# Two layers of graph attention on eight cores: a group of score products two steps later, a row load behind fewer casts, a broadcast one step sooner

**Profile.** How to read it: one execution, slowest core, us unless ns; L and a number is a source line. 1 busy time by engine, 2 the same in 40 slices (tenths; PEclk the granted TensorE clock), 3 DMA queues, 4 the chain that set the end, 5 groups by cost and what they waited for, 6 DMA issues and landing times.

```text
span 598.3 us, 12959 instructions; the slowest of 8 cores (593.9 to 598.6 us)
## 1 busy us (share of the span) xinstructions
PE 567.5 (95%) x5049; PEld 187.1 (31%) x5049; DVE 538.1 (90%) x820; ACT 465.6 (78%) x1021; POOL 100.8 (17%) x110
## 2 busy tenths in 40 slices
PE   4599999989999998989998999999999999999997
PEld 3334433223333332222222223333222233232224
DVE  7799896999999999999998899695899998989937
ACT  3789978977887669757779985985988879898813
POOL 0000000000000000000432433232434323333400
PEclk9899999999999998999999999999999999999999
DMA  8899999999999944000003000000000000000000
GB/s 241 290 345 341 346 335 345 344 323 345 341 338 342 337 173 141 2 1 2 2 1 141 2 2 1 2 1 2 2 1 1 2 1 2 2 1 2 2 2 12
DMA packets 11301, 76.48 MB, mean 128 GB/s; under 512 B 2073, under 2 KB 2073, under 8 KB 2658
## 3 DMA queue, kind: packets, MB, share of 16 engines
q1 hardware_dynamic: 11234, 75.59, 37.3%
HBM read 75.31 MB, written 0.28 MB: 126 GB/s over the span
## 4 chain that ended last, share of the span: by engine, by line
PE 44%; DMA 21%; ACT 16%; DVE 11%; issue 7%; ACTq 0%; DVEq 0%; SPq 0%
PE ps L1665 27%; DMA raw<-in_adj 19%; PE ps L1677 13%; ACT pos L416 6%; DVE T L1103 4%; ACT Ws L712 3%; DVE T0s L1103 2%; DVE T L962 2%; PE ps L1715 1%; DMA R<-row_scores 1%; ACT R L673 1%; ACT M L697 1%; ACT bt L509 1%; ACT Mt L684 1%; DMA x_h<-in_x 1%
## 5 line engine op out<-in xcount | busy, mean ns | idle before, releaser
L962 DVE SCALAR_TENSOR_TENSOR T<-r,th,pos 128x1024 f32<-128x1024 f32 x128 | 158.3, 1278 | 11.4 <-ACT pos L416 7.0
L416 ACT ACTIVATE pos<-raw 128x2048 bf16<-128x2048 int32 x64 | 121.3, 1906 | 33.2 <-DMA raw<-in_adj 33.1
L1103 DVE SCALAR_TENSOR_TENSOR T<-R,th,ps 128x512 f32<-128x512 f32 x182 | 121.6, 740 | 13.4 <-ACT ps L692 13.2
L712 ACT ACTIVATE Ws<-h,bt 128x64 f32<-128x64 f32 x512 | 128.8, 337 | 4.3 <-PE ps L1677 3.7
L1460 PE MATMUL ps<-T,wh 128*32 128x512 f32 x1024 | 119.9, 601 | 5.5 <-DVE T L962 5.5
L1665 PE MATMUL ps<-T,Ws 128*32 128x512 f32 x1088 | 122.9, 592 | 0.0
L395 POOL TENSOR_SCALAR T0s<-R,th 128x512 f32<-128x512 f32 x13 | 11.7, 898 | 334.0 <-PE ps L1665 290.8
L1665 PE MATMUL ps<-T0s,Ws 128*32 128x512 f32 x544 | 63.6, 607 | 4.5 <-ACT Ws L712 2.0
L1469 PE MATMUL ps<-T,d0e 128*32 128x512 f32 x512 | 64.4, 603 | 2.0 <-DVE T L962 2.0
L1103 DVE SCALAR_TENSOR_TENSOR T0s<-R,th,ps 128x512 f32<-128x512 f32 x91 | 62.2, 740 | 4.3 <-issue 2.0
L1677 PE MATMUL ps<-T,dz 128*2 128x512 f32 x544 | 63.5, 592 | 1.8 <-issue 1.8
(11 more groups left out here) (238 smaller groups left out, 488.6 us busy)
## 6 DMA issues: line engine op xcount, KB each, us to landing
raw<-in_adj SPq DMA_DIRECT2D x64, 1024.0 KB, 19.2
R<-row_scores SPq DMA_DIRECT2D x3, 2048.0 KB, 8.8
x_h<-in_x SPq DMA_DIRECT2D x2, 512.0 KB, 5.1
A0s<-in_qkv SPq DMA_DIRECT2D x1, 390.0 KB
bt<-in_a SPq DMA_DIRECT2D x1, 256.0 KB
row_scores<-A0s SPq DMA_DIRECT2D x1, 144.0 KB
bt<-in_Pw SPq DMA_DIRECT2D x1, 128.0 KB
out<-res SPq DMA_DIRECT2D x1, 128.0 KB, 2.2
```

What stands on the lines that cost most here:

```text
L416: nc.scalar.activation(pos[:, u // 2 % PN, :, u % 2 * CH:(u % 2 + 1) * CH], raw[:, u % RS, :, :], ACT.Relu)\
L712: w = nc.scalar.activation(Ws[:, u, h, :], h0[:, jt, :], ACT.Copy, scale=dd[:, jt, S * H + h:S * H + h + 1])
L962: nc.vector.scalar_tensor_tensor(out=T0[:, num % TS, :], in0=r0[:, p % 2, :], scalar=th0[:, jt:jt + 1], in1=pos[:, (p * NG1 + jt // UJ) % ...
L1103: p = nc.vector.scalar_tensor_tensor(out=T[u][:, h, :], in0=R[g % 2][:, h, :], scalar=th[:, jt, S * H + h:S * H + h + 1], in1=M[:, num % U ...
```

**Timings so far.**

| what | value |
| --- | --- |
| time, median of 3 runs (lowest to highest) | 600.1 us (599.93 to 600.27) |
| the profiled execution: its own time; span of its slowest core, 7 | 600.57 us; 598.6 us |
| spans of the eight cores | 593.9 to 598.6 us |
| busy on core 7: PE, DVE, ACT | 567.5 us, 538.1 us, 465.6 us |
| DMA share, 100 to 200 us; 200 to 220 us; 220 to 240 us | 1.00; 0.67; 0.48 |
| PE's granted clock, 140 to 160 us; 160 to 220 us; 220 to 240 us | 0.91; 1.00; 0.91 |
| ACT's wait for the first tables' bias (`bmnE`, DVE), once | 3.6 us |
| load of `R` from `row_scores`: issue to landing, at 215.7 us | 9.34 us |

**Task.**

```python
def L0(h, adj):                                   # 4096 nodes, 64 features, adjacency 4096 x 4096
    Wh = h @ W
    e = leaky(Wh @ a_src [:, None] + Wh @ a_dst [None, :], 0.2)
    return elu(softmax(where(adj > 0, e, NEG_BIG), axis=1) @ Wh)

def L1(h, edges):                                 # 8 edge classes, 8 heads
    Q, K, V = h @ Qw + Qb, h @ Kw + Kb, h @ Vw + Vb
    S1 = einsum('id,kdh->ikh', Q, A1); S2 = einsum('jd,kdh->jkh', K, A2)
    # edges is clipped to at most class 7; below 0 there is no edge class
    e = leaky(S1[i, edges[i, j]] + S2[j, edges[i, j]], 0.2), 0 where edges < 0
    return einsum('ijh,jhd->ihd', softmax(e, axis=1), V) @ Pw + Pb

h = relu(layernorm(x)); x = x + L0(h, adj)
h = relu(layernorm(x)); x = x + L1(h, adj)
```

**Modification.** Three places. In pass 2 the second group of scores, `t_scores(1)`, is issued by PE after `jq` 7 and not after `jq` 5 (pass 3 stays). SP's load of `R0` waits for cast 59 (`last_under_rows` is 58, the last load that lands in slot 1 or 2 of `raw`) and not for cast 64. The product that broadcasts the early maximum stands after `jq` 11 of the last pass and not 12, and DVE takes it up after tile 27 and not 28.

```diff
+            rows_lo, rows_hi = 2 * H * CH * 4, 3 * H * CH * 4
+            raw_lo, slot = PN * UJ * CH2 * 2, UJ * CH * 4
+            last_under_rows = max(u for u in range(NU1) if raw_lo + u % RS * slot < rows_hi
+                                  and raw_lo + (u % RS + 1) * slot > rows_lo)
...
-            sp.wait_ge(cast_done, NU1 - 1 + 1)
+            sp.wait_ge(cast_done, last_under_rows + 1)
             load_rows(0, 0)
             sp.wait_ge(t0_made, NP * NT)
...
-                    if p == NP - 1 and jt == 28:
+                    if p == NP - 1 and jt == 27:
                         dve.wait_ge(bmE_ps, 1)
                         link(nc.vector.tensor_copy(bmxE[:, :], ps[:, 5, P:P + H]))
...
                     if p > 1 and jq == 2:
                         t_scores(2 * (p - 2))
-                    if p > 1 and jq == 5:
+                    if p > 1 and jq == (7 if p == 2 else 5):
                         t_scores(2 * (p - 2) + 1)
...
-                    if p == NP - 1 and jq == 12:
+                    if p == NP - 1 and jq == 11:
                         pe.wait_ge(bmE_rep, 1)
                         nc.tensor.matmul(ps[:, 5, P:P + H], bmrepE[:, :], identF[0:H, 0:H], start=True, stop=True)\
                             .then_inc(bmE_ps, 1)
```

**Forecast.** PE and DVE were taken to set the pace in layer 0, with DVE carrying the chain from 240 to 300 us; only DVE's gain counted, 600.1 - 2.7 = 597.4 us, range 595.3 to 599.2 us.

**After the run.** Run time stayed within half a per cent, down by 0.26%.

The kernel takes 599.1 us at the median where the kernel before took 600.66 us beside it; the ratio is 0.9974, 95% interval 0.9966 to 0.9981, so 1.6 us (0.26%) are gained. The profiled execution took 599.14 us; its slowest core is now core 5.

What follows compares the result with a forecast made beforehand.

Steps and rivals of the forecast that it cites:

- 600.1 - 2.7: Whole kernel: base time of 600.1 us less DVE's gain of 2.7 us, giving 597.4 us.
- PE gains 3.3 us by the scores' move: Pass 2, PE: 2.02 us idle for the bank ACT evicts late, plus 1.3 us of slower products, are saved.
- DVE gains 2 to 2.7 us, and DVE's gain reaches the end: Layer 0, DVE: its 2.09 us wait in pass 3 and short slot waits go; DVE carries the chain from 240 us.
- DVE's gain eaten by some other wait: Pass 3: a milder case in which DVE's gain is lost, no change; within 0.2% had chance 0.14.
- The row load can start 11 us sooner and lands at 219 to 222 us: DMA queue behind the last raw loads: row load starts some 11 us sooner, landing at 219 to 222, not 225.1 us.
- ACT's wait for `R` goes, and so does most of PE's wait of 2.01 us at layer 1's start: Earlier row load and broadcast: ACT's 2.04 us wait goes, with most of PE's 2.01 us and its slow products.
- The last cast ends 4.3 us before DVE needs it, so the casts don't eat the gain: End of layer 0: last cast ends at 215.7 us, 4.3 us before DVE's tile 28, so casts cost nothing.
- the way to a slower kernel that the prediction feared: Row load among last raw loads delays the last cast; DVE waits 5 us at tile 28, 602.4 us; slower 0.06.

**Why the direction was right and the size and the reason were not.**

The main cause of the measured 1.6 us is that SP issues the first row load sooner, and not a faster pace of PE or DVE. ACT's first exponentials of layer 1 read `R`, the row scores replicated to all partitions, and can't start before this load has landed; after that 7.9 us of ACT work and 365.3 us of the rest follow on every core where DVE isn't late. The change lets the load be issued about 1.4 us before the end of the last cast, where it was issued after it before, and in the mean over the cores the first exponential on `R` starts at 221.7 us for 223.2, 1.5 us sooner. With this wait alone changed the kernel kept 0.2% of the 0.26% (ratio 0.998, 0.9971 to 0.9988); with only the scores and the broadcast moved it gained nothing that can be measured (ratio 1.0003, 0.9995 to 1.0012). The prediction had the direction right, but its sum, 600.1 - 2.7, held DVE's gain alone and nothing for the row load, which is the part that paid; its base of 600.1 us was also 0.6 us below the 600.66 us that the kernel before took beside the change.

- "PE gains 3.3 us by the scores' move." The stall did go (the scores start without a wait, and the sixteen products behind them take 1.93 us for 3.23). The size was read from the slowest core alone, which had the longest stall: 2.02 us, where the eight cores had 0, 0, 0.92, 0.92, 1.11, 1.23, 1.68 and 2.02 us. On core 0, with 0.92 us of idle time, the products behind it took 1.92 us and nothing was lost to the clock.
- "DVE gains 2 to 2.7 us, and DVE's gain reaches the end." This is the step that failed. On core 7 DVE did end layer 0 2.8 us sooner; over the cores it was 0.6 us in the mean. The wait of 2.09 us for PE's sums in pass 3, which most of this gain was read from, was core 7's alone: the other seven cores had 0.19 to 0.86 us there. And what DVE gained didn't reach the end: that DVE is busy without a break from 240 us on doesn't say that its own pace sets when that stretch starts. Before, ACT waited 2.04 us for `R` on core 7 and 1.41 to 3.87 us on the others, so what DVE gained ran into that wait. With the scores and the broadcast moved alone it grew from 2.8 to 4.8 us in the mean. The prediction had a case of this kind, DVE's gain eaten by some other wait, but looked for it in pass 3 and not at layer 1's start.
- "The row load can start 11 us sooner and lands at 219 to 222 us." It started 1.9 us sooner on core 7 and landed there at 222.5 us, on others at 219.8 to 223.8. The casts alone would have allowed nearly 16 us, since the 59th ends at 200 us in the trace of before; but the wait for casts was only one of two: SP also waits for the store of the row scores, and the store, queued behind the raw loads at 194.3 us on core 7 and 194.8 us on core 5, lands 19.5 and 20.4 us later. With the cast wait shortened to 4.6 us, 14.2 us of waiting for the store took its place. When the store was queued ahead of the last five raw loads as well, the kernel fell to 597.8 us, close to the predicted 597.4: that is another kernel, and the nearness is chance.
- "ACT's wait for `R` goes, and so does most of PE's wait of 2.01 us at layer 1's start." ACT's wait on core 7 grew to 3.57 us, as the tables came 4.1 us sooner and `R` only 2.6. PE's wait stayed at 2.03 us: PE's second group of weights stands on ACT behind four more exponentials and two evictions, so where `R` comes late it follows 7.9 us after `R`, however soon or late that is.
- "The last cast ends 4.3 us before DVE needs it, so the casts don't eat the gain." They didn't. With the store and the row load queued sooner the last cast ended 1.4 us later in the mean, and 0.95 us of slack was left on the core with the latest cast. So the way to a slower kernel that the prediction feared, a row load that delays the last cast, is real in kind, but didn't reach DVE.

How much of the 1.6 us is due to the moves isn't settled: the kernels with and without them (0.9974 and 0.998) have overlapping intervals. The moves can count only on a core where DVE ends layer 0 late enough against the landing of `R`. With the row load's wait changed alone, that was so on the slowest core, which had a stall of 2.34 us in pass 2, and DVE's lateness cost it 0.5 us there. With the store queued sooner it was so on every core, and there the kernel with the moves took 597.8 us and the one without them 599.3 us.

**What to carry to other kernels.**

Before a wait is shortened, list every wait that stands between the engine's queue and the issue, and ask what each will end at once the first is gone: here a store's landing was hidden behind a wait for casts that ended only 1.4 us later. A small store that a later load depends on is worth trying ahead of the bulk loads of its queue, as soon as its data is there. And a stall that differs from core to core is to be read on all cores. The slowest core is the one that happened to be the slowest in that execution, and what it could gain isn't what the time gains, since the end is the latest of several times that lie within a microsecond or two.

**What the runs showed of the hardware.**

- A DMA's time from issue to landing depended above all on what stood ahead of it in its queue. The store of 144 KB took 19.5 us on core 7 and 20.4 us on core 5, behind six or seven raw loads of 1 MB, each of which took about 20 us itself; the 2 MB row load took 8.6 us on core 5 when it was issued after the store had landed (7.4 to 9.9 us over the cores of the four kernels with the late store), and 21.0 us on core 4 when it was issued at 200.9 us behind raw loads (20.3 to 22.1 us over the cores of the two with the store queued sooner). The Trainium skill, "DMA: Bandwidth & Descriptors", section "Queues, rings and completion order", says that each DMA engine takes the descriptors of a ring in the ring's order, with a DMA's completion counted only after the earlier writes of that engine. The traces agree as far as they go: with the store issued five loads sooner, at 178.4 us on core 4, nothing waited for it any more when the row load was issued at 200.9 us.
- The row load seems to have slowed the raw loads ahead of it: with it queued at about 200 us the last cast ended at 216.1 us in the mean and not at 214.7, and on core 4 it waited 1.09 us for its raw load (0.47 us with the change alone). The store of 144 KB had moved ahead of the last five raw loads in the same run, and its share wasn't measured apart.
- PE's granted clock after an idle time wasn't the same from core to core. After the stall of 2.02 us in pass 2 on core 7 sixteen products took 3.23 us for 1.90, and the granted clock was 0.59 from 153.0 to 156.3 us and 1.00 from there to 160 us: most of the first stretch was at 1.2 GHz, all of the second at 2.4 GHz. After the wait of 2.01 us at layer 1's start sixteen products took 1.92 us on core 0, 2.53 us on core 7 and 3.62 us on core 4, all before the change, with a granted clock of 1.00, 0.73 and 0.53 over these products.
